# Folding two layer norms of a four-layer attention kernel into the stages behind them, and making the last layer's first low-rank product from two tiles

## The chip, the cores and the metric

One Trainium2 chip, 8 cores. Every core runs the same program on one of eight batch elements; nothing is exchanged between cores. The metric is the time of the slowest core in device microseconds. TensorE multiplies into PSUM, VectorE and ScalarE compute from PSUM and SBUF, GpSimd computes from SBUF alone, and the SyncE queue issues nearly all transfers. Everything is synchronised by semaphores that the program writes out by hand.

## The reference

Each core takes `x` (128 tokens by 256 channels, fp32) and a context of the same shape through four layers: a non-local block, an attention with instance norm, a transformer block with self-attention, cross-attention and a feed-forward part, and a recurrent block. What matters here is the third layer and the head of the fourth:

```
h   = x + attn_self(layernorm(x) * ln1_s + ln1_b) @ w_ao + b_ao
q   = (layernorm(h) * ln2_s + ln2_b) @ w_q + b_q
h2  = h + attn_cross(q, context) @ w_co + b_co
h3  = h2 + gelu((layernorm(h2) * ln3_s + ln3_b) @ w1 + b1) @ w2 + b2
xa  = layernorm(h3) * ln1_w + ln1_b                       # the fourth layer
sx  = concat([state - xa[:1], xa[:-1] - xa[1:]])
xxx = tanh((xa + sx * maa_x) @ maa_w1)                    # 256 -> 5 * 32
xm  = xa + sx * (maa_stack + xxx @ maa_w2)                # five mixes
```

Scores are `(q @ k) / 4 * mask - 10000 * (1 - mask)`, with 16 heads of 16 channels. A layer norm subtracts the row's mean and divides by its standard deviation.

## The kernel before

There are no loops over tiles: one core's activations are one tile of 128 tokens, kept token-major (tokens on partitions, 256 channels along a row) for norms and residuals, and channel-major (two halves of 128 channels, tokens along a row) for the projections. The program of each engine is one straight list of instructions in the order of the source, so an instruction that waits holds up everything behind it on its engine. All weights are loaded by SyncE at the start; the counter `late_in` says that the last ten transfers have landed.

TensorE's list has gaps filled by `keep_warm(n, bank)`, n matmuls of a zero tile (128x256, bf16), whose results nobody reads.

A layer norm is `ln(i, x, ...)` on VectorE: statistics (`bn_stats`, `bn_aggr`), then a square root on ScalarE (`ln_scale`), the reciprocal and the normalised tile XH on VectorE, two transposes on TensorE (`turn_ln`), and scale and shift while the two halves are copied out as LNT, one by ScalarE and one by VectorE. `ln_done(i)` is TensorE's wait for both. i is 0 ahead of self-attention, 1 ahead of cross-attention, 2 ahead of the feed-forward part, 3 and 4 in the last layer.

`attention(a)` (a = 0 self, 1 cross) projects the queries, computes scores in four groups of four heads, masks them on VectorE (`masked`), adds the fill (`filled` on VectorE for groups 0 and 3, `fills` on GpSimd for 1 and 2), takes maxima, exponentiates on ScalarE (16 heads, one instruction each), transposes, copies out (`copied`), weights the values (`context`), scales by the sums into CT2, and adds two matmuls with WO into the bank AO_BANK, which already holds the residual. The counter `ct_ready` releases these two.

The feed-forward part is 16 matmuls of 128x128 with W1, gelu with bias b1 from PSUM (eight instructions of ScalarE), and 8 matmuls of 128x256 with W2 on top of the residual X4B. Then, in the last layer, LNT and its neighbour by one token (LNX holds one more column in front, filled by two small copies from ENC) give SX, and `shifted` makes XI = xa + sx * maa_x, which TensorE multiplies by maa_w1 (MW1).

Of the kernel before, what the change touches and what calls it, by code (L numbers as in the profile page):

```python
# [8 lines left out]
F32 = mybir.dt.float32  # L9
# [7 lines left out]
P = 128  # L17
# [34 lines left out]
AO_BANK = 3  # L52
# [8 lines left out]
LATE = 10  # L61

# [25 lines left out]
def four_layers(nc, first, cols, rows, kv_mask, bits, enc, masks, wh, wo, w_ff1, w_ff2, w3, maa_w1, maa_w2, td_w1, td_w2,  # L88
                sel, gather, out):
    with ExitStack() as stack:  # L90
# [44 lines left out]
        def rv(name):  # L135
# [11 lines left out]
        cell_act = sb("cell_act", [P, 8])  # L147
        X0S = sb("X0S", [P, N])
# [27 lines left out]
        SD = sb("SD", [P, 2, 128])  # L176
        XM = sb("XM", [P, N])
# [20 lines left out]
        XH = sb("XH", [P, 5, N])  # L198
# [1362 lines left out]
```

## Time and profile before

| | |
|---|---|
| median of 3 runs | 121.92 us (121.42 to 122.06) |
| the profiled execution | 121.76 us |
| its span, slowest core (core 6) | 120.0 us |
| span of the other cores | 117.8 to 119.7 us |
| busy share PE, DVE, ACT, POOL | 89%, 64%, 55%, 20% |
| granted TensorE clock, core 6 | 1.000 |

The span is the time from a core's first to its last instruction; 1.76 us of the measured time lie around it. PE's busy share holds the `keep_warm` matmuls (35.7 us of its 106.5). The clock is given as a share of 2.4 GHz. PE, DVE, ACT, POOL and SP are TensorE, VectorE, ScalarE, GpSimd and SyncE.

### The profile page before, as it was taken

Reading aid. Unit: us, or ns where it says so; the run is one execution under the profiler, and the core shown is the slowest. Engines: PE = TensorE matmul, PEld = TensorE weight load, DVE = VectorE, ACT = ScalarE, POOL = GpSimd, SP = SyncE. Lnnn points to the kernel's source line nnn. Section 1 sums busy time; section 2 is a strip of 40 time slices with the busy share of each in tenths; the row PEclk is TensorE's granted clock in tenths of the full one; section 3 lists DMA queues with packets and bytes.
Section 4 is the critical chain, followed back from the end, with each engine's and each line's share of the span. In section 5 each row is a group of like instructions: output and inputs, shape, how many; then the busy total and the mean of one; then the engine's idle time right before and its main releaser. Section 6 shows DMA issues by size and latency. Waiting matters only on the chain.

```text
span 120.0 us, 2472 instructions; the slowest of 8 cores (117.8 to 120.0 us)
## 1 busy us (share of the span) xinstructions
PE 106.5 (89%) x942; PEld 74.8 (62%) x942; DVE 76.2 (64%) x206; ACT 66.0 (55%) x184; POOL 24.3 (20%) x49
## 2 busy tenths in 40 slices
PE   6959989999999797879888889899899999998790
PEld 4835635554367475545665547698677999575480
DVE  4028869988276657995659993400739599953732
ACT  2202187888865218997365987675284733231560
POOL 4001203323840502500006200000006419100000
PEclk9999999999999999999999999999999999999999
DMA  2176899999996100000000000000000000000001
GB/s 85 25 188 168 230 306 299 305 326 304 360 311 273 54 2 0 0 0 5 0 0 0 0 5 0 0 0 0 5 0 0 0 5 8 0 0 0 0 0 44
DMA packets 4094, 9.93 MB, mean 83 GB/s; under 512 B 1041, under 2 KB 2674, under 8 KB 3698
## 3 DMA queue, kind: packets, MB, share of 16 engines
q1 hardware_dynamic: 4072, 9.77, 26.1%
q8 instruction: 7, 0.11, 0.4%
q14 instruction: 5, 0.04, 0.1%
q10 hardware_dynamic: 10, 0.00, 0.0%
HBM read 9.64 MB, written 0.13 MB: 81 GB/s over the span
## 4 chain that ended last, share of the span: by engine, by line
PE 62%; DVE 17%; ACT 8%; DMA 6%; issue 3%; POOL 1%; SPq 1%; DVEq 0%; POOLq 0%; ACTq 0%
PE PS L1015 9%; DMA fst<-in_first_dram 6%; ACT AREA L542 4%; PE PS L1131 4%; PE PS L1145 4%; PE PS L1326 3%; PE PS L1373 3%; PE PS L1332 3%; DVE XH L771 2%; DVE AREA L790 2%; PE PS L1003 2%; DVE NMX L802 2%; PE PS L1270 2%; PE PS L1307 2%; PE PS L1103 2%
## 5 line engine op out<-in xcount | busy, mean ns | idle before, releaser
L1015 PE MATMUL PS<-FILLER 128*128 128x256 bf16 x246 | 35.7, 282 | 1.6 <-POOL FILLER L367 0.9
L1015 PEld LDWEIGHTS PS<-FILLER 128*128 128x128 bf16 x246 | 23.0, 101 | 9.0 <-issue 2.5
L542 ACT ACTIVATE AREA<-AREA,NMX 128x128 f32<-128x128 f32 x32 | 12.4, 390 | 1.8 <-DVE NMX L802 1.8
L689 DVE TENSOR_REDUCE NMX<-PS 128x2 f32<-128x512 f32 x16 | 10.3, 683 | 1.0 <-PE PS L1103 0.9
L497 ACT ACTIVATE AREA<-PS 128x512 f32<-128x512 f32 x16 | 9.0, 596 | 2.3 <-PE PS L1131 2.0
L410 POOL TENSOR_TENSOR AREA<-AREA,FILL 128x512 f32<-128x512 f32 x4 | 5.0, 1269 | 20.8 <-DVE AREA L790 20.8
L1293 PE MATMUL PS<-IDENT,AREA 128*128 128x128 f32 x32 | 5.2, 285 | 1.9 <-ACT AREA L542 1.8
L790 DVE SCALAR_TENSOR_TENSOR AREA<-PS,MASKS 128x512 f32<-128x512 f32 x8 | 5.5, 686 | 1.6 <-PE PS L1252 1.5
L431 POOL TENSOR_TENSOR WORK<-WORK,SX 128x256 f32<-128x256 f32 x2 | 1.4, 723 | 24.4 <-ACT WORK L578 24.4
L542 ACT ACTIVATION_READ_ACCUMULATOR AREA<-AREA,NMX 128x1 f32 x32 | 6.1, 190 | 0.0
L525 ACT ACTIVATE LNX<-PS,col 128x128 f32<-128x128 f32 x5 | 2.3, 458 | 6.6 <-PE PS L1209 6.6
L1293 PEld LDWEIGHTS PS<-IDENT,AREA 128*128 128x128 f32 x32 | 3.4, 141 | 4.0 <-ACT AREA L542 4.0
L802 DVE TENSOR_REDUCE NMX<-AREA 128x4 f32<-128x512 f32 x8 | 5.5, 684 | 0.5 <-POOL AREA L410 0.4
L1131 PE MATMUL PS<-QS,KS 64*128 64x256 bf16 x32 | 5.5, 272 | 0.2 <-ACT QS L491 0.2
L1103 PE MATMUL PS<-KS,QS 64*128 64x256 bf16 x32 | 5.0, 271 | 0.3 <-ACT QS L483 0.2
L1252 PE MATMUL PS<-KT,QT 32*128 32x128 f32 x64 | 4.0, 320 | 1.1 <-ACT QT L531 0.9
L875 DVE COPY LNX<-ENC 128x2 f32<-128x2 f32 x2 | 0.2, 168 | 7.4 <-PE PS L1332 7.4
L1145 PE MATMUL PS<-AREA,VV 128*32 128x256 f32 x64 | 4.9, 390 | 0.0
L914 DVE TENSOR_TENSOR_SCAN AREA<-WORK,PS 128x512 f32<-128x512 f32 (+1 forms) x5 | 4.8, 990 | 0.0
L1252 PEld LDWEIGHTS PS<-KT,QT 32*128 32x128 f32 x64 | 2.6, 182 | 2.7 <-issue 2.5
L471 ACT ACTIVATE KS<-PS,col 128x512 bf16<-128x512 f32 x3 | 2.0, 690 | 4.1 <-PE PS L1030 4.1
L1131 PEld LDWEIGHTS PS<-QS,KS 64*128 64x128 bf16 x32 | 1.8, 94 | 3.7 <-ACT AREA L497 1.8
(275 smaller groups left out, 225.8 us busy)
## 6 DMA issues: line engine op xcount, KB each, us to landing
W<-in_w_ff_dram SPq DMA_DIRECT2D x2, 1024.0 KB, 14.6
W<-in_w_dram SPq DMA_DIRECT2D x1, 2048.0 KB, 16.1
WH<-in_wh_dram SPq DMA_DIRECT2D x2, 768.0 KB, 13.3
SEL<-in_sel_dram SPq DMA_DIRECT2D x1, 704.0 KB, 16.7
row<-in_rows_dram SPq DMA_DIRECT2D x1, 640.0 KB, 15.5
WO<-in_wo_dram SPq DMA_DIRECT2D x1, 512.0 KB, 16.6
BITS<-in_bits_dram SPq DMA_DIRECT2D x2, 192.0 KB
fst<-in_first_dram SPq DMA_DIRECT2D x1, 256.0 KB, 2.9
```

Of the source, the lines that this page charges most:

```text
L410: g.tensor_tensor(SM[:, a, hs, :], SM[:, a, hs, :], FILL[:, a, :].unsqueeze(1).to_broadcast([P, 4, C]), ALU.add).then_inc(sc_filled, 1)
L497: s.activation(PT[:, h, :, :], pair(3 + h % 2), ACT.Exp, scale=float(D1) ** -0.5).then_inc(t_exp, 1)
L542: last = s.activation(SM[:, a, h, :], SM[:, a, h, :], ACT.Exp, bias=NMX2[:, a, h:h + 1], accum_out=RS2[:, a, n:n + 1])
L689: v.tensor_reduce(NMX[:, :, h], pair(h % 3), AX.X, ALU.max, negate=True).then_inc(s_max, 1)
L790: v.scalar_tensor_tensor(out=SM[:, a, 4 * k:4 * k + 4, :], in0=PS[:, 4 * (k % 2):4 * (k % 2) + G, 0:C], scalar=float(D2) ** -0.5, in1=MASK ...
L802: v.tensor_reduce(NMX2[:, a, 4 * k:4 * k + 4], SM[:, a, 4 * k:4 * k + 4, :], AX.X, ALU.max, negate=True).then_inc(sc_nmax, 1)
L1015: mm(pair(bank)[:, 0, :].rearrange("p (r n) -> p r n", r=2), FILLER[:, :], FILLER[:, :].unsqueeze(1).to_broadcast([P, 2, P]), start=True, ...
L1103: last = mm(PS[:, h % 3, q * N:(q + 1) * N], QS[r:r + ROWS1, m, q * 128:(q + 1) * 128], KS[r:r + ROWS1, m, :], start=True, stop=True)
L1131: last = mm(PS[:, 3 + h % 2, k * N:(k + 1) * N], KS[r:r + ROWS1, m, k * 128:(k + 1) * 128], QS[r:r + ROWS1, m, :], start=True, stop=True)
L1145: last = mm(PS[32 * i:32 * i + 32, 6 + j % 2, (j // 2) * N:(j // 2 + 1) * N], VV[:, k, VC * h:VC * h + 32], PT[:, h, k, :], start=(k == 0) ...
L1252: last = mm(PS[:, 4 * (t % 2) + g, 0:C], QT[32 * g:32 * g + 32, a, t, :], KT[32 * g:32 * g + 32, a, t // 2, :], start=True, stop=True)
L1293: last = tr(PS[:, bank, g * C:(g + 1) * C], SM[:, a, 4 * k + g, :], IDENT[:, :])
```

## The change

**Norms 1 and 2** are folded. The mean is taken off beforehand: GpSimd makes a centred residual (`residual_centred`, X2BC and X3BC) and a WO whose rows have mean zero (`wo_centred`, WOC, from row means that ScalarE accumulates). While TensorE adds the attention's output into AO_BANK, it also makes the centred sum channel-major, from the same CT2 (banks XT_BANK), so that there is nothing to transpose: ScalarE and VectorE copy it out with the scale `ln2_s` or `ln3_s`. The division by the standard deviation comes later. For cross-attention it is the scalar of `masked`, and the bias of the queries is multiplied by the deviation (two matmuls of LQ with a diagonal tile DIAG). For the feed-forward part, VectorE multiplies the product with W1 by 1/deviation, spread over partitions by a matmul (RSDB), before the gelu, which now reads SBUF. The shifts `ln2_b` and `ln3_b` become biases: four matmuls ahead of norm 0 (into LQ), and 16 matmuls with W1 as the stationary side and one column of `ln3_b` as the moving side (FB), inside cross-attention in the place of eight `keep_warm`.

**The last layer**: xa + sx * maa_x is a sum of xa and its shifted view, so GpSimd makes two versions of maa_w1 (MWAB), and TensorE multiplies both tiles (8 matmuls for 4); XI is gone. A table load of ScalarE (Exp) stands ahead of the copy-out of norm 3 instead of behind it, SELU behind the two Tanh instead of ahead, the two ENC copies ahead of the wait for the feed-forward part instead of behind it.

Semaphores of the first layer are merged without a change of order. The diff, cut to its core (indentation shortened):

```
+    for e in range(2):
+        last = g.tensor_scalar(DBQ[:, e, :], IDENT[:, :], BQS[:, e:e + 1], None, ALU.mult)
+    last.then_inc(dbq_ready, 1)
...
+    def residual_centred(a, to, x):
+        g.tensor_scalar(to, x[:, :], BMV[:, a, 0:1], MB[:, a:a + 1], ALU.subtract, ALU.add).then_inc(centred_ready, 1)
+    def wo_centred(a):
+        pool.wait_ge(row_means, a + 2)
+        for c in range(2):
+            last = g.tensor_scalar(WOC[:, a, c, :], WO[:, a, c, :], WOM[:, a, c:c + 1], None, ALU.add)
+        last.then_inc(centred_ready, 1)
+    pool.wait_ge(biased, 1)
+    pool.wait_ge(ln_var, 1)
+    pool.wait_ge(row_means, 1)
+    residual_centred(0, X2BC, X2B)
+    wo_centred(0)
     pool.wait_ge(fill_ready, 1)
     fills(0)
+    wo_centred(1)
+    pool.wait_ge(res_copied, 1)
+    g.tensor_tensor(X3B[:, :], XN[:, :], rv("b_co"), ALU.add).then_inc(res_ready, 1)
+    pool.wait_ge(res_ready, 1)
+    residual_centred(1, X3BC, X3B)
     fills(1)
-    pool.wait_ge(xi_ready, 2)
+    pool.wait_ge(late_in, 16 * LATE)
+    for c in range(2):
+        step(g.tensor_scalar(MWAB[:, 1, c, :], MW1[:, c, :], cv("maa_x", c), None, ALU.mult))
+        g.tensor_tensor(MWAB[:, 0, c, :], MW1[:, c, :], MWAB[:, 1, c, :], ALU.subtract).then_inc(mwab_ready, 1)
+    pool.wait_ge(sx_ready, 1)
...
+    act.wait_ge(rows_b_in, 16)
+    for i, name in enumerate(("b_ao", "b_co")):
+        last = s.activation(JUNK[:, i, :], rv(name), ACT.Copy, scale=-1.0 / N, accum_out=MB[:, i:i + 1])
+    last.then_inc(row_means, 1)
     def ln_scale(i):
-        s.activation(VEP[:, i:i + 1], BMV[:, i, 1:2], ACT.Sqrt, bias=(eps if i < 4 else eps_of_double)[:, :]).then_inc(ln_std, 1)
+        if i == 1:
+            s.activation(VEP[:, i:i + 1], BMV[:, i, 1:2], ACT.Sqrt, scale=float(D2), bias=eps_16[:, :]).then_inc(ln_std, 1)
+        else:
+            s.activation(VEP[:, i:i + 1], BMV[:, i, 1:2], ACT.Sqrt, bias=(eps if i < 4 else eps_of_double)[:, :]).then_inc(ln_std, 1)
+    def ln_folded(i, name):
+        act.wait_ge(ln_tr, i + 1)
+        s.activation(LNT[:, i, 0, :], PS[:, XT_BANK[0], 0:C], ACT.Copy, scale=cv(name)).then_inc(ln_act, 1)
+        ln_scale(i)
+        if i == 1:
+            s.activation(XN[:, :], PS[:, AO_BANK, 0:N], ACT.Copy).then_inc(res_copied, 1)
     def ln_turned(i, names):
+        if i == 3:
+            s.activation(cell_act[:, 7:8], eps[:, :], ACT.Exp)
...
-            s.activation(QT[:, a, 2 + par, :], PS[:, 5, 0:C], ACT.Identity, scale=cv("parity", par),
-                         bias=cv(("bq_self", "bq_cross")[a], 2 + par)).then_inc(qt_act, 1)
+            if a == 0:
+                s.activation(QT[:, a, 2 + par, :], PS[:, 5, 0:C], ACT.Identity, scale=cv("parity", par),
+                             bias=cv("bq_self", 2 + par)).then_inc(qt_act, 1)
+            else:
+                s.activation(QT[:, a, 2 + par, :], PS[:, 5, 0:C], ACT.Copy, scale=cv("parity", par)).then_inc(qt_act, 1)
...
+    act.wait_ge(folded_mm, FOLDED_MM["query_bias"])
+    s.activation(LQ[:, :], PS[:, 1, 0:N], ACT.Copy, scale=float(D2) ** -0.5).then_inc(lq_ready, 1)
+    act.wait_ge(wo_in, 16)
+    for a in range(2):
+        for c in range(2):
+            last = s.activation(JUNK[:, 2 + 2 * a + c, :], WO[:, a, c, :], ACT.Copy, scale=-1.0 / N, accum_out=WOM[:, a, c:c + 1])
+        last.then_inc(row_means, 1)
     attention(0)
-    ln_turned(1, ("ln2_s", "ln2_b"))
+    ln_folded(1, "ln2_s")
     attention(1)
-    ln_turned(2, ("ln3_s", "ln3_b"))
+    ln_folded(2, "ln3_s")
-        act.wait_ge(ff_mm, o // 2 + 1)
-        s.activation(HF[:, o, :], PS[:, 4 + o // 2, (o % 2) * C:(o % 2 + 1) * C], ACT.Gelu_apprx_tanh,
-                     bias=cv("b1", o)).then_inc(ff_act, 1)
...
+        step(v.bn_stats(BST[:, i, :], x))
+        v.memset(cell[:, i:i + 1], 0.0)
+        v.bn_aggr(BMV[:, i, :], BST[:, i, :]).then_inc(ln_var, 1)
+        dve.wait_ge(ln_tr, i + 1)
+        v.tensor_scalar(LNT[:, i, 1, :], PS[:, XT_BANK[1], 0:C], cv(name, 1), None, ALU.mult).then_inc(ln_dve, 1)
+        dve.wait_ge(ln_std, i + 1)
+        if scaled:
+            step(v.reciprocal(RSD[:, i:i + 1], VEP[:, i:i + 1]))
+            v.tensor_scalar(DIAG[:, i - 1, :], IDENT[:, :], RSD[:, i:i + 1], None, ALU.mult).then_inc(ln_hat, 1)
+        else:
+            v.tensor_scalar(DIAG[:, i - 1, :], IDENT[:, :], VEP[:, i:i + 1], None, ALU.mult).then_inc(ln_hat, 1)
+            step(v.reciprocal(RSD[:, i:i + 1], VEP[:, i:i + 1]))
-            v.tensor_scalar(QT[:, a, par, :], PS[:, 4, 0:C], cv("parity", par), cv(("bq_self", "bq_cross")[a], par),
-                            ALU.mult, ALU.add).then_inc(qt_dve, 1)
+            if a == 0:
...
-            v.scalar_tensor_tensor(out=SM[:, a, 4 * k:4 * k + 4, :], in0=PS[:, 4 * (k % 2):4 * (k % 2) + G, 0:C], scalar=float(D2) ** -0.5,
+            v.scalar_tensor_tensor(out=SM[:, a, 4 * k:4 * k + 4, :], in0=PS[:, 4 * (k % 2):4 * (k % 2) + G, 0:C],
+                                   scalar=RSD[:, 1:2] if a else float(D2) ** -0.5,
...
     attention(0)
-    ln(1, after_attention, ("ln2_s", "ln2_b"),
-       lambda: v.tensor_tensor(X3B[:, :], after_attention, rv("b_co"), ALU.add).then_inc(res_ready, 1))
+    ln_folded(1, after_attention, "ln2_s", False)
     attention(1)
-    ln(2, after_attention, ("ln3_s", "ln3_b"),
-       lambda: v.tensor_tensor(X4B[:, :], after_attention, rv("b2"), ALU.add).then_inc(res_ready, 1))
+    ln_folded(2, after_attention, "ln3_s", True)
+    dve.wait_ge(folded_mm, FOLDED_MM["deviations"])
+    step(v.tensor_copy(RSDB[:, :], PS[:, 2, 0:C]))
+    for j in range(FF // N):
+        dve.wait_ge(ff_mm, j + 1)
+        v.tensor_tensor(U[:, 2 * j:2 * j + 2, :], half(4 + j, 0), RSDB[:, :].unsqueeze(1).to_broadcast([P, 2, C]),
+                        ALU.mult).then_inc(ff_scaled, 1)
+        if j == 0:
+            v.tensor_tensor(X4B[:, :], after_attention, rv("b2"), ALU.add).then_inc(res_ready, 1)
+    dve.wait_ge(enc_in, 16)
+    for i in range(2):
+        v.tensor_copy(LNX[:, 3 + i, :, 0:1], ENC[:, :, 1 - i:2 - i])
...
-        keep_warm((20, 14, 14, 14, 14)[i], 5)
+        if i == 0:
+            pe.wait_ge(dbq_ready, 1)
+            pe.wait_ge(cleared, 3)
+            for c in range(2):
+                mm(PS[:, 1, 0:N], cv("ln2_b", c).to_broadcast([P, P]), weight(3, c), start=(c == 0), stop=False)
+            for e in range(2):
+                last = mm(PS[:, 1, e * P:(e + 1) * P], ONESF[:, :], DBQ[:, e, :], start=False, stop=(e == 1))
+            last.then_inc(folded_mm, 1)
+        keep_warm((14, 14, 14, 14, 14)[i], 5)
-            last = tr(PS[:, TURN_BANK[c], 0:C], XH[:, i, c * 128:(c + 1) * 128], IDENT[:, :])
+            last = tr(PS[:, TURN_BANK[c], 0:C], XH[:, max(i - 2, 0), c * 128:(c + 1) * 128], IDENT[:, :])
...
+        else:
+            pe.wait_ge(lq_ready, 1)
+            pe.wait_ge(ln_hat, 2)
+            query_bias(0)
+        if a == 1:
+            query_bias(1)
+                pe.wait_ge(*((res_copied, 1) if a else (lq_ready, 1)))
...
-        keep_warm((0, 8)[a], 3)
+        if a == 1:
+            pe.wait_ge(late_in, 16 * LATE)
+            for o in range(FF // P):
+                for c in range(2):
+                    last = mm(PS[:, 0, N + o:N + o + 1], W1[:, c, o * P:(o + 1) * P], cv("ln3_b", c), start=(c == 0), stop=(c == 1))
+            last.then_inc(folded_mm, 1)
...
+        pe.wait_ge(centred_ready, max(CENTRED[k] for k in (("residual_self", "wo_self"), ("residual_cross", "wo_cross"))[a]))
-        last.then_inc(ao_mm, 1)
+            if c == 1:
+                last.then_inc(ao_mm, 1)
+            for e in range(2):
+                if c == 0:
+                    mm(PS[:, XT_BANK[e], 0:C], block_of((X2BC, X3BC)[a], e), IDENT[:, :], start=True, stop=False)
+                last = mm(PS[:, XT_BANK[e], 0:C], block_of(WOC[:, a, c, :], e), CT2[:, a, c, :], start=False, stop=(c == 1))
+        last.then_inc(ln_tr, 1)
...
-    turn_ln(1)
-    turn_ln(2)
-    pe.wait_ge(res_ready, 2)
-    mm(PS[:, 0, 0:N], IDENT[:, :], X4B[:, :], start=True, stop=False)
-    pe.wait_ge(late_in, 16 * LATE)
+        if o == 2:
+            pe.wait_ge(ln_hat, 3)
+            mm(PS[:, 2, 0:C], ONESF[:, :], DIAG[:, 1, :], start=True, stop=True).then_inc(folded_mm, 1)
+    pe.wait_ge(res_ready, 2)
+    mm(PS[:, 0, 0:N], IDENT[:, :], X4B[:, :], start=True, stop=False)
...
-    keep_warm(15, 5)
-    for c in range(2):
-        pe.wait_ge(xi_ready, c + 1)
-        last = mm(PS[:, 0, 0:C], MW1[:, c, 0:128], XI[:, c, :], start=(c == 0), stop=(c == 1))
-    last.then_inc(tanh_mm, 1)
-    for c in range(2):
-        last = mm(PS[0:DM, 2, 0:C], MW1[:, c, 128:160], XI[:, c, :], start=(c == 0), stop=(c == 1))
-    last.then_inc(tanh_mm, 1)
-    keep_warm(2, 5)
+    keep_warm(4, 5)
+    pe.wait_ge(mwab_ready, 2)
+    pe.wait_ge(ln_act, 4)
+    pe.wait_ge(ln_dve, 4)
+    for to, ns in ((PS[:, 0, 0:C], slice(0, P)), (PS[0:DM, 2, 0:C], slice(P, NF * DM))):
+        for c in range(2):
+            mm(to, MWAB[:, 0, c, ns], LNT[:, 3, c, :], start=(c == 0), stop=False)
+            last = mm(to, MWAB[:, 1, c, ns], LNX[:, 3, c, 0:C], start=False, stop=(c == 1))
```

On TensorE, the end of self-attention and the start of cross-attention. In these names CT is CT2, MN is X2BC, KS is WOC, SQ is DIAG and SD is LQ. Before:

```order
L1307 MATMUL PS<-WO,CT 128x256 x2
L1015 MATMUL PS<-FILLER 128x256 x14
L1209 MATMUL PS<-IDENT,XH 128x128 x2
L1015 MATMUL PS<-FILLER 128x256 x4
L1222 MATMUL PS<-LNX,WH 128x128 x4
```

The same place on TensorE, of the changed kernel, up to the first query bias:

```order
L1443 MATMUL PS<-WO,CT 128x256
L1448 MATMUL PS<-IDENT,MN 128x128
L1449 MATMUL PS<-CT,KS 128x128
L1448 MATMUL PS<-IDENT,MN 128x128
L1449 MATMUL PS<-CT,KS 128x128
L1443 MATMUL PS<-WO,CT 128x256
L1449 MATMUL PS<-CT,KS 128x128 x2
L1123 MATMUL PS<-FILLER 128x256 x4
L1338 MATMUL PS<-LNX,WH 128x128 x2
L1345 MATMUL PS<-SQ,SD 128x128
```

Four narrow matmuls now stand between the two with WO, two behind them, and the transposes are gone.

On TensorE, inside cross-attention, between the last scores and the context. Before:

```order
L1252 MATMUL PS<-KT,QT 128x128 x4
L1015 MATMUL PS<-FILLER 128x256 x8
L1293 MATMUL PS<-IDENT,AREA 128x128 x4
L1015 MATMUL PS<-FILLER 128x256 x4
L1293 MATMUL PS<-IDENT,AREA 128x128 x4
L1286 MATMUL PS<-X3B,IDENT 128x256
```

And the same stretch of TensorE in the changed kernel, where W is W1 and col holds `ln3_b`:

```order
L1392 MATMUL PS<-col,W 128x1 x16
L1426 MATMUL PS<-IDENT,AREA 128x128 x4
L1123 MATMUL PS<-FILLER 128x256 x4
L1426 MATMUL PS<-IDENT,AREA 128x128 x4
L1419 MATMUL PS<-X3B,IDENT 128x256
```

Sixteen matmuls with one moving column stand where eight fillers stood, ahead of the transposes of the first group.

On GpSimd, from the residual of self-attention to the fills of cross-attention, in the changed kernel (KS is WOC, EX is X3BC); before, only the rows on X2B, V and AREA were there:

```order
L441 TENSOR_TENSOR X2B<-X,row 128x256
L447 TENSOR_TENSOR V<-VE,row 128x8x16 x2
L452 TENSOR_SCALAR MN<-X2B,BMV,MB 128x256
L458 TENSOR_SCALAR KS<-WO,WOM 128x256 x2
L436 TENSOR_TENSOR AREA<-AREA,FILL 128x512 x2
L458 TENSOR_SCALAR KS<-WO,WOM 128x256 x2
L470 TENSOR_TENSOR X3B<-XN,row 128x256
L452 TENSOR_SCALAR EX<-X3B,BMV,MB 128x256
```

Three instructions moved in ahead of the fills of self-attention, and two (the second WOC) right behind them; X3B came over from VectorE.

## Rows read from the trace of the kernel before

**Rows 1.** Spans and mean granted clock, the slowest core.

```profile
core 6: 120.0 us, clock 1.000
```

**Rows 2.** Chain of waits, norm 1: start, length in us, what.

```profile
55.88 1.20 PE PS L1307 x4
...
57.10 0.43 DVE BST L766
...
59.94 1.13 PE PS L1222 x8
```

**Rows 3.** TensorE's timeline in cross-attention: start, us, operation, in brackets the idle time before.

```profile
65.29 1.05 PE L1015 MATMUL PS<-FILLER 128*128 128x256 bf16 x8
66.37 0.66 PE L1293 MATMUL PS<-IDENT,AREA 128*128 128x128 f32 x4
...
69.46 0.66 PE L1293 MATMUL PS<-IDENT,AREA 128*128 128x128 f32 x4 [0.45 <-ACT AREA L542]
...
71.00 0.65 PE L1293 MATMUL PS<-IDENT,AREA 128*128 128x128 f32 x4
...
72.22 0.43 PE L1270 MATMUL PS<-AREA,V 128*32 128x128 f32 x8
72.57 1.24 PE L1307 MATMUL PS<-WO,CT 128*128 128x256 f32 x4
```

**Rows 4.** Chain of waits, the feed-forward part and the start of norm 3.

```profile
76.81 3.69 PE PS L1326 x32
80.49 3.47 PE PS L1332 x16
...
83.99 0.24 DVE LNX L875 x2
```

**Rows 5.** Timeline of TensorE's weight loads, around two matmuls of 16 columns.

```profile
107.00 0.30 PEld L1392 LDWEIGHTS PS<-SEL,AREA 128*128 128x128 f32 x2
107.22 0.73 PEld L1455 LDWEIGHTS PS<-W,AREA 128*128 128x128 f32 x4
```

**Rows 6.** VectorE's timeline: the last fill of self-attention, two copies of cross-attention.

```profile
50.30 0.68 DVE L796 TENSOR_TENSOR AREA<-AREA,FILL 128x512 f32<-128x512 f32 x1
...
69.55 1.29 DVE L820 COPY AREA<-PS 128x512 f32<-128x512 f32 x2
```

**Rows 7.** VectorE's timeline in the last layer: the same sum alone and beside GpSimd.

```profile
91.73 0.43 DVE L889 TENSOR_TENSOR WORK<-WORK,LNX 128x256 f32<-128x256 f32 x1
...
92.71 1.00 DVE L889 TENSOR_TENSOR WORK<-WORK,LNX 128x256 f32<-128x256 f32 x1
```

**Rows 8.** GpSimd's timeline.

```profile
32.48 1.23 POOL L401 TENSOR_SCALAR XN<-XM,MOM 128x256 f32<-128x256 f32 x1
...
39.24 0.72 POOL L415 TENSOR_TENSOR X2B<-X,row 128x256 f32<-128x256 f32 x1 [4.71 <-DVE X L761]
...
47.17 2.50 POOL L410 TENSOR_TENSOR AREA<-AREA,FILL 128x512 f32<-128x512 f32 x2 [6.37 <-DVE AREA L790]
...
92.71 0.72 POOL L431 TENSOR_TENSOR WORK<-WORK,SX 128x256 f32<-128x256 f32 x1
```

**Rows 9.** ScalarE's timeline at the start of self-attention.

```profile
43.65 0.46 ACT L531 ACTIVATE QT<-PS,col 128x128 f32<-128x128 f32 x1 [1.71 <-PE PS L1222]
44.89 0.37 ACT L536 ACTIVATE KT<-PS,col 128x128 f32<-128x128 f32 x1 [0.78 <-PE PS L1229]
...
45.62 1.28 ACT L537 ACT_TABLE_LOAD   x1
```

**Rows 10.** Chain of waits, the head of the last layer.

```profile
88.01 0.54 PE PS L1340 x4
88.55 0.56 PE PS L1343 x4
89.10 0.32 PE PS L1015 x2
89.43 0.68 PE PS L1351 x16
```

More of the change, by code:

```diff
@@ L61 @@
 LATE = 10
+FIRST_MM = {name: i + 1 for i, name in enumerate(("pg", "k", "mt", "th", "at", "y", "v", "q"))}
+FIRST_ACT = dict(mt=1, th=2, at=3)
+FOLDED_MM = dict(query_bias=1, ff_bias=2, deviations=3)
+CENTRED = dict(residual_self=1, wo_self=2, wo_cross=3, residual_cross=4)
 COLS = {}
@@ L147, in four_layers @@
         cell_act = sb("cell_act", [P, 8])
+        eps_16 = sb("eps_16", [P, 1])
+        ONESF = sb("ONESF", [P, P])
+        BQS = sb("BQS", [P, 2])
+        DBQ = sb("DBQ", [P, 2, P])
+        MB = sb("MB", [P, 2])
+        WOM = sb("WOM", [P, 2, 2])
+        RSDB = sb("RSDB", [P, C])
+        FB = sb("FB", [P, FF // P])
         X0S = sb("X0S", [P, N])
@@ L176, in four_layers @@
         SD = sb("SD", [P, 2, 128])
+        X2BC, X3BC, LQ = (x[:, :, :].rearrange("p q n -> p (q n)") for x in (MN, EX, SD))
+        DIAG = SQ
+        WOC = KS[:, :, :].rearrange("p m n -> p (m n)").bitcast(F32).rearrange("p (a c n) -> p a c n", a=2, c=2)
         XM = sb("XM", [P, N])
@@ L574, in _ @@
             s.activation(TXB[:, :], PS[0:DM, 2, 0:C], ACT.Tanh).then_inc(tanh_ready, 1)
+            for e in range(2):
+                last = s.activation(SELU[:, e, :], SEL[:, 0, :], ACT.Copy, scale=cv("u", e))
+            last.then_inc(selu_ready, 1)
             for i, f in enumerate((MIX_R, MIX_G)):
@@ L770, in ln @@
                 step(v.reciprocal(RSD[:, i:i + 1], VEP[:, i:i + 1]))
[L771 removed]
+                v.tensor_scalar(XH[:, max(i - 2, 0), :], x, BMV[:, i, 0:1], RSD[:, i:i + 1], ALU.subtract, ALU.mult).then_inc(ln_hat, 1)
                 if meanwhile:
@@ L871, in shifted @@
                                            op0=ALU.mult, op1=ALU.add).then_inc(done, 1)
-            dve.wait_ge(enc_in, 16)
-            for i in range(2):
-                v.tensor_copy(LNX[:, 3 + i, :, 0:1], ENC[:, :, 1 - i:2 - i])
             ln(3, PS[:, 0, 0:N], ("l3ln1_s", "l3ln1_b"),
@@ L1039, in _ @@
                 last = mm(PS[:, 0, j * 128:(j + 1) * 128], CTX[:, j * 128:(j + 1) * 128], part_of("w_pg"), start=True, stop=True)
-            last.then_inc(pg_mm, 1)
-            mm(PS[:, 4, 0:N], part_of("wk"), CTX, start=True, stop=True).then_inc(k_mm, 1)
+            last.then_inc(first_mm, 1)
+            mm(PS[:, 4, 0:N], part_of("wk"), CTX, start=True, stop=True).then_inc(first_mm, 1)
             keep_warm(9, 7)
@@ L1061, in _ @@
             pe.wait_ge(mrow_in, 32)
-            mm(PS[:, 3, N:N + 1], row[0:1, P:2 * P], ONES[:, 0:1], start=True, stop=True).then_inc(v_mm, 1)
+            mm(PS[:, 3, N:N + 1], row[0:1, P:2 * P], ONES[:, 0:1], start=True, stop=True).then_inc(first_mm, 1)
             keep_warm(2, 7)
             pe.wait_ge(x1_ready, 1)
-            mm(PS[:, 5, N:2 * N], part_of("wq"), X1[:, :], start=True, stop=True).then_inc(q_mm, 1)
+            mm(PS[:, 5, N:2 * N], part_of("wq"), X1[:, :], start=True, stop=True).then_inc(first_mm, 1)
             pe.wait_ge(bits_in, 16)
@@ L1222, in of_queries, with query_bias @@
                         last = mm(PS[:, 4 + e, 0:C], block_of(weight(3 * a, c), e), LNT[:, a, c, :], start=(c == 0),
-                                  stop=(c == 1))
-                    last.then_inc(qe_mm, 1)
+                                  stop=(c == 1 and a == 0))
+                    if a == 0:
+                        last.then_inc(qe_mm, 1)
+                def query_bias(e):
+                    mm(PS[:, 4 + e, 0:C], block_of(LQ, e), DIAG[:, 0, :], start=False, stop=True).then_inc(qe_mm, 1)
                 def of_keys(e):
```

94 lines of the change are left out of this document (57 added, 37 removed).

## The prediction

> **What bounds the kernel now.** I read the spans first: the slowest core takes 120.0 us at the full TensorE clock [rows 1], so nothing here is explained by a clock that falls. The execution behind these rows took 121.76 us, 0.16 under the median of 121.92. Next I read the chain of waits. It runs through all engines: a chain of short dependent steps, not one full engine. Around norm 1 the reader is to see the shape that the change attacks: the two matmuls with WO begin at 55.88 and are done at 57.08, VectorE starts its statistics at 57.10, and the projections of the queries begin at 59.94 [rows 2]. For 2.86 us TensorE has nothing real to do. Norm 2 looks the same: WO from 72.57 to 73.81 [rows 3], W1 at 76.81, 3.0 us later [rows 4]. Last I read TensorE's timeline between the two norms. There ScalarE's exponentials set the pace, and TensorE waits for them: the third group's transposes start at 69.46 after 0.45 us of idleness [rows 3]. So TensorE has slack in this stretch, but not much, and the change puts work there.
>
> **Prices.** A 128-column fp32 matmul in a row of such costs 3.69/16 = 0.23 us, one of 256 columns 3.47/8 = 0.43 [rows 4]; the trace has two records for each.
>
> **Norm 1.** From 55.88: WO's first half 0.43, four narrow matmuls 0.92, WO's second half 0.43. The second half waited for CT2 before (two times 0.43 took 1.20); now its operand is there first. Statistics can start at about 57.85, 0.75 later than before. Two more narrow matmuls, 0.46, run beside them. VectorE needs some 0.65 for both statistics, then copies its half out with about 0.4, and TensorE projects at 58.95 instead of 59.94: 1.0 earlier. ScalarE's half, its square root and VectorE's diagonal fit behind: the bias matmul is due 0.46 after the start of projections, and root and diagonal take about that. The two bias matmuls cost 0.46 on TensorE. The mask now reads its scalar per partition; I allow 0.1 for two of them on the path. Net **-0.45**. The X3B sum went to GpSimd, which has 3 us for it and X3BC (0.72 and 1.23 by [rows 8]) before it is asked for a fill.
>
> **The sixteen one-column matmuls.** Their moving side is nothing, but each loads 128x128 fp32 weights, twice. The nearest rows are matmuls of 16 columns: two loads begin at 107.00 and the next pair at 107.22, 0.11 each [rows 5]. 32 loads make 3.5 us, where eight fillers held 65.29 to 66.37 [rows 3]. All times here are those of before; norm 1's gain moves all alike. TensorE is free at 68.8, then come transposes 0.45, fillers 0.45, transposes 0.45, residual 0.43: the third transposes start at 70.6 instead of 69.46, and the fourth at 71.85 instead of 71.00. VectorE is squeezed too: its first copy can't start before 69.4, where it stood at 68.6, and with copies of 0.64 [rows 6] and three short ones between them the last copy ends 1.0 late, and with it the last context (72.22 before). **+1.0**. From below the bound is 0, if loads without a moving side overlap better than those rows: at 0.06 each the block would end at 67.2, and the 0.45 us waits and the fillers would swallow it. From above it is 1.2. I take 1.0, by the row it is nearest to.
>
> **Norm 2** repeats norm 1 with no query bias: 3.07 us from WO to W1 where it was 4.17 (72.64 to 76.81): **-1.1**. Then what was hidden comes out: X4B's matmul, 0.43, stood in the wait for the copy-out and now stands between W1 and W2, and the matmul that spreads the deviations takes 0.23: **+0.66**. The scaling on VectorE (four of about 0.4) and the eight gelu run beside the W1 matmuls; only the last pair comes after them, and W2 reads it more than 2 us later. Costed at nothing; if the cover were gone, it would be 0.4 plus 0.7.
>
> **GpSimd beside VectorE.** `wo_centred(1)` stands right behind the fills of self-attention, which end at 49.67 (47.17 + 2.50, [rows 8]). VectorE wants to start `filled(3)` at 50.30 [rows 6], a sum of two SBUF tiles, and from there its list is the path to the end of self-attention. Such a sum took 0.43 us alone, and 1.00 when a GpSimd sum of 0.72 began with it at 92.71 [rows 7, 8]: it waited for GpSimd to finish. How long one WOC instruction takes no row shows: 0.72 is a sum of two tiles, 1.23 a subtract and multiply with two scalars [rows 8]. It has one scalar and one operation, so I take the middle, 0.98: it ends at 50.65, **+0.35**; the bounds are 0.1 (0.72) and 0.6 (1.23). The Trainium skill says why, in "SBUF — State Buffer", section "Who interferes with whom": a VectorE instruction with two SBUF inputs contends with a GpSimd instruction that reads SBUF, and who comes first keeps the shared ports for the whole instruction. By that, the trace agrees with its 1.00 us.
>
> The first WOC pair and X2BC run between 40.8 and about 45.8. They meet `filled(0)`, whose follower waits for scores anyway, and are over before the fill at 47.17. Nothing.
>
> **ScalarE in self-attention** gets LQ and four accumulating copies, about 2.3 us, between the copy-out of norm 0 (done at 41.9) and QT at 43.65. QT slips to about 44.2, but the next in line, KT, waits until 44.89 [rows 9], so it is hidden; without that gap it would cost 0.5. TensorE ahead of norm 0 gets 1.3 us for six fillers of 0.11; its idle 0.7 us takes it but for **+0.05**.
>
> **Last layer.** The two ENC copies leave the chain, 0.24 with overlap [rows 4]: **-0.15**. The transposes end at 86.38. The Exp table load, 1.28 us [rows 9], now begins when the root ends at 85.1 and ends at 86.4: the copy-out starts 0.1 late, and TensorE begins at about 87.1 instead of 88.01. But it has eight matmuls of 0.23 instead of four, done at 88.9, and the mixes, which it issued at 89.43 behind two fillers [rows 10], start at about 89.05: **-0.35**. The shift, 0.9 us earlier at the start, is nearly eaten by the doubled product, because TensorE takes its list in order and the mixes stand behind all eight.
>
> **Sum**: -0.45 + 1.0 - 1.1 + 0.66 + 0.35 + 0.05 - 0.15 - 0.35 = 0.0. Against 121.76 that is 121.8, and 121.9 beside the median. Two norms give 2 us back, and weights, GpSimd and uncovered matmuls take as much.
>
> **Rivals.**
> - *The one-column matmuls are hidden.* The waits of 0.45 us ahead of two transposes and twelve fillers speak for it, the load distance of 0.11 against. It takes the 1.0 out: 120.9.
> - *The clock falls (slower).* For 3.5 us TensorE streams next to nothing. No row has such a stretch; fillers keep the clock at 1.000 [rows 1], and the change takes eight of them away just there. If it falls from 2.4 to 1.2 GHz at the end of the block, the 2.2 us of transposes, fillers and residual behind it double: +2.0, 123.9. It decides from the first transposes behind the block that take twice their time. The Trainium skill, "TensorE: Matmul & The Clock Gate", Part 1, has the throttled clock as the default that activity lifts.
> - *GpSimd costs more.* If `filled(3)` is passed over by both WOC instructions, or the first pair is late for the fill at 47.17, another 0.9: 122.8. Against it: at 92.71 VectorE had its turn after one GpSimd instruction.
> - *The folding gives more than I have*, because the XT matmuls overlap VectorE's statistics better: 0.6 less, 121.3 or under. Against it stands the price of ten more matmuls.
>
> **How the numbers follow.** Forecast 0.42, hidden matmuls 0.25, clock 0.13, GpSimd 0.12, more from the folding 0.08. A measurement tells about 0.5% from no change, that is 121.3 and 122.5. The second and last case make faster 0.33, clock and GpSimd slower 0.25, and the forecast the same 0.42. The forecast's own range is 121.3 to 122.4 (the bounds of GpSimd's price and 0.3 for the steps around the norms). For 8 in 10 the range goes from 120.8, just under the hidden case, to 123.2, leaving out most of the clock's.
>
> **What would show it.** After the change: WO to projections about 3.1 us at both norms; a block of one-column matmuls 3.5 us long, and the third transposes right behind a busy TensorE instead of an idle one; `filled(3)` of self-attention at over 0.9 us; W1 to W2 with 0.66 us between; mixes 0.35 us earlier after norm 3. I am wrong if the block is much shorter than 3 us, if the clock row is under 1, or if the matmuls with WO wait for GpSimd's WOC.

## The result, and the profile after

The changed kernel takes 125.28 us (median of 4 runs, 124.51 to 126.38), the kernel before 121.86 beside it: a ratio of 1.029, interval 1.025 to 1.033. It is slower by 3.4 us, outside the predicted range. The profiled execution took 124.81 us, 3.05 more than the one of before.

All ratios compare undisturbed executions, those within 1.5% of a kernel's fastest, which trims the slow end of a kernel whose clock falls for different lengths, so the median of all its executions stands beside them.

First the spans and clocks of the changed kernel:

```profile
core 2: 123.0 us, clock 0.972
core 3: 120.7 us, clock 0.986
core 5: 120.4 us, clock 0.986
```

Before, the slowest core stood at 1.000 [rows 1]. After, no core in any of the four executions has more than 0.986. So the next question is where the clock is missing. The table by stretches for core 2 (length, TensorE's busy time and records, granted clock) says it:

```profile
60.00:66.77 6.77, 5.94 (x67) 1.00 0.00 0
66.77:73.60 6.83, 6.83 (x32) 0.50 0.01 2
73.60:80.00 6.40, 5.93 (x65) 1.00 0.00 0
```

For 6.83 us the clock stands at half, 1.2 GHz, and at 2.4 GHz on both sides. TensorE's timeline of the same core shows what it did before and meanwhile, to be read against [rows 3]:

```profile
64.32 0.50 PE L1380 MATMUL PS<-KT,QT 32*128 32x128 f32 x8
64.92 5.33 PE L1392 MATMUL PS<-col,W 128*128 128x1 f32 x32
70.11 1.09 PE L1426 MATMUL PS<-IDENT,AREA 128*128 128x128 f32 x4
71.00 1.06 PE L1123 MATMUL PS<-FILLER 128*128 128x256 bf16 x4
71.85 1.06 PE L1426 MATMUL PS<-IDENT,AREA 128*128 128x128 f32 x4
72.70 1.04 PE L1419 MATMUL PS<-X3B,IDENT 128*128 128x256 f32 x2
73.56 0.63 PE L1426 MATMUL PS<-IDENT,AREA 128*128 128x128 f32 x4
...
76.06 0.43 PE L1403 MATMUL PS<-AREA,V 128*32 128x128 f32 x8
76.41 0.70 PE L1443 MATMUL PS<-WO,CT 128*128 128x256 f32 x2
```

The block of one-column matmuls is not 3.5 us long but 5.33: the clock falls 1.85 us after its start, at 66.77, and what is left of the block goes at half speed. Behind it a group of four transposes takes 1.09 where it took 0.66. The idle time ahead of the third transposes is gone; they start at 73.56 (69.46 before, [rows 3]). The last contexts and WO follow 3.84 us later than before.

The cores do not lose the clock at the same moment. On cores 3 and 5, which stand at 0.986, the block is 3.78 and 3.73 us long, so the clock falls only at its very end, and the third transposes start 7.0 us behind its start, against 8.64 on core 2. The time of the kernel is that of the slowest core, so the earliest falls decide.

The chain of waits around norm 1, norm 2, the feed-forward part and the last layer (start, length, what), the answers to [rows 2], [rows 4] and [rows 10]:

```profile
55.92 0.63 PE PS L1443 x2
...
57.91 0.43 DVE BST L859
...
58.94 0.68 PE PS L1338 x4
...
64.92 5.33 PE PS L1392 x32
...
79.46 1.13 PE PS L1463 x8
80.59 0.22 PE PS L1461 x2
80.81 2.68 PE PS L1463 x24
83.49 0.43 PE PS L1468 x2
83.93 3.47 PE PS L1471 x16
87.42 0.43 DVE BST L845
...
92.48 0.68 PE PS L1490 x16
```

A ledger from the starts in both profiles (core 2 after, core 6 before), after minus before:

| stretch | after | before | difference in it | predicted |
|---|---|---|---|---|
| up to WO of norm 1 | 55.92 | 55.88 | +0.04 | +0.05, and +0.35 for GpSimd |
| WO to the block (the fillers before) | 64.92 | 65.29 | -0.41 | -0.45 |
| block to WO of norm 2 | 76.41 | 72.57 | +4.21 | +1.0 |
| WO of norm 2 to W1 | 79.46 | 76.81 | -1.19 | -1.1 |
| W1 to W2 | 83.93 | 80.49 | +0.79 | +0.66 |
| W2 to the mixes | 92.48 | 89.43 | -0.39 | -0.50 |
| sum | | | +3.05 | 0.0 |

Behind the mixes nothing changes. One row decides the case: the block.

Last, GpSimd and VectorE where the prediction expected a collision. First GpSimd's timeline, then VectorE's:

```profile
47.20 2.51 POOL L436 TENSOR_TENSOR AREA<-AREA,FILL 128x512 f32<-128x512 f32 x2 [2.25 <-DVE AREA L887]
49.69 2.13 POOL L458 TENSOR_SCALAR KS<-WO,WOM 128x256 f32<-128x256 f32 x2
```

```profile
50.35 0.68 DVE L894 TENSOR_TENSOR AREA<-AREA,FILL 128x512 f32<-128x512 f32 x1
```

`filled(3)` starts at 50.35 and takes 0.68, as before [rows 6]. It is GpSimd that pays: this pair of WOC instructions takes 2.13, the first pair took 1.83. The four by themselves (shortest, median, longest in ns, first and last start):

```profile
L458 POOL TENSOR_SCALAR KS<-WO,WOM x4: 917/930/1232, 43.1 to 50.6; 128x256 f32<-128x256 f32 x4
```

### The profile page after: what moved, and what is told of

The parts are those of the page before. It is cut to its first block, busy times and chain, and to the rows that moved or that the text cites. A ratio compares the mean times of both kernels' runs of the same rounds, so it can differ in the third digit from the quotient of the medians.

```text
span 123.0 us, 2557 instructions; the slowest of 8 cores (120.4 to 123.0 us)
## 1 busy us (share of the span) xinstructions
PE 111.0 (90%) x961; PEld 81.6 (66%) x961; DVE 76.5 (62%) x210; ACT 68.5 (56%) x198; POOL 35.8 (29%) x64
## 4 chain that ended last, share of the span: by engine, by line
PE 68%; DVE 15%; DMA 6%; ACT 5%; issue 3%; POOL 1%; SPq 1%; DVEq 0%; POOLq 0%; ACTq 0%
PE PS L1123 8%; DMA fst<-in_first_dram 6%; PE PS L1392 4%; PE PS L1239 4%; PE PS L1253 4%; PE PS L1463 3%; PE PS L1512 3%; DVE AREA L887 3%; PE PS L1471 3%; PE PS L1426 3%; PE PS L1111 2%; DVE NMX L900 2%; PE PS L1403 2%; PE PS L1211 2%; PE PS L1338 2%
## 5 line engine op out<-in xcount | busy, mean ns | idle before, releaser
L1123 PE MATMUL PS<-FILLER 128*128 128x256 bf16 x191 | 29.5, 288 | 1.9 <-POOL FILLER L386 0.9
L1123 PEld LDWEIGHTS PS<-FILLER 128*128 128x128 bf16 x191 | 18.0, 103 | 8.2 <-issue 2.3
L1426 PE MATMUL PS<-IDENT,AREA 128*128 128x128 f32 x32 | 5.9, 317 | 0.9 <-ACT AREA L614 0.9
L918 DVE COPY AREA<-PS 128x512 f32<-128x512 f32 x6 | 4.0, 686 | 4.1 <-PE PS L1426 4.1
L1426 PEld LDWEIGHTS PS<-IDENT,AREA 128*128 128x128 f32 x32 | 4.6, 171 | 2.3 <-ACT AREA L614 1.9
L1392 PEld LDWEIGHTS PS<-col,W 128*128 128x128 f32 x32 | 5.2, 260 | 0.3 <-DVE AREA L887 0.3
L1392 PE MATMUL PS<-col,W 128*128 128x1 f32 x32 | 5.3, 301 | 0.1
L1463 PE MATMUL PS<-LNX,W 128*128 128x128 f32 x32 | 4.0, 277 | 0.5 <-ACT LNX L583 0.5
L458 POOL TENSOR_SCALAR KS<-WO,WOM 128x256 f32<-128x256 f32 x4 | 4.0, 1002 | 1.0 <-ACT AREA L632 1.0
```

Source lines behind the costliest of these rows:

```text
L1123: mm(pair(bank)[:, 0, :].rearrange("p (r n) -> p r n", r=2), FILLER[:, :], FILLER[:, :].unsqueeze(1).to_broadcast([P, 2, P]), start=True, ...
L1392: last = mm(PS[:, 0, N + o:N + o + 1], W1[:, c, o * P:(o + 1) * P], cv("ln3_b", c), start=(c == 0), stop=(c == 1))
L1426: last = tr(PS[:, bank, g * C:(g + 1) * C], SM[:, a, 4 * k + g, :], IDENT[:, :])
L1463: last = mm(PS[:, 4 + o // 2, (o % 2) * C:(o % 2 + 1) * C], W1[:, c, o * P:(o + 1) * P], LNT[:, 2, c, :], start=(c == 0), stop=(c == 1))
```

## The experiments

The theory after the result: the block costs some 1.0 to 1.4 us of load time, and some 3 us because the clock falls in it. The rival: the loads themselves are the cost, whatever the clock does, or the clock falls because eight fillers are gone.

**The products left out.** In the changed kernel the sixteen matmuls go and the eight fillers come back. This leaves the product of `ln3_b` with W1 out of the bias.

```diff
-                    for o in range(FF // P):
-                        for c in range(2):
-                            last = mm(PS[:, 0, N + o:N + o + 1], W1[:, c, o * P:(o + 1) * P], cv("ln3_b", c), ...)
-                    last.then_inc(folded_mm, 1)
+                keep_warm((0, 8)[a], 3)
```

> The changed kernel without its sixteen one-column matmuls, the eight fillers back in their place; FB is b1 alone, so the part of the feed-forward bias that comes from ln3_b is left out. Theory: the whole loss sits in that block (its loads and the clock that falls in it). The rest of the change then shows its own net: from the changed trace, first exponentials 0.5 us earlier, norm 2 1.0 earlier, the feed-forward part 0.8 longer, the ENC copies 0.15 and the head of the last layer 0.25 earlier, in sum -1.1 us: ratio 0.991, clock 1.000. Rival, the clock falls or time is lost elsewhere in the change: ratio over 1.01.

Measured: 120.88 us, ratio 0.9917 (0.9891 to 0.9943), in the profiled execution clock 1.000 on seven cores and 0.996 on one. TensorE's timeline has the old waits again:

```profile
65.04 1.05 PE L1122 MATMUL PS<-FILLER 128*128 128x256 bf16 x8
...
69.14 0.66 PE L1422 MATMUL PS<-IDENT,AREA 128*128 128x128 f32 x4 [0.45 <-ACT AREA L614]
```

Without the block the kernel is 1.0 us under the one before: the block costs the whole loss of 3.4 us and that gain as well.

**The same loads, with something streamed.** Each of the sixteen matmuls streams its column 128 times over, into columns that nobody reads. The result is the same.

```diff
-  last = mm(PS[:, 0, N + o:N + o + 1], W1[...], cv("ln3_b", c), ...)
+  last = mm(PS[:, 0, N + o:N + o + 128], W1[...], cv("ln3_b", c).to_broadcast([P, 128]), ...)
```

> The changed kernel, with each of the sixteen matmuls streaming 128 equal columns instead of one (later ones overwrite the surplus; the results stay). The weight loads are the same 32. Theory of the clock: with columns streaming it stays at 2.4 GHz, the block takes 32 times 0.111 = 3.55 us instead of 5.33, all behind it runs at full rate: ratio 1.00 (0.99 to 1.005), so about 1.0 us of the loss is load time and 2.5 to 3 us clock. Rival, the loads themselves are slow beside streaming or the clock falls by the weight loads: block over 4.5 us, ratio as the changed kernel's 1.029.

Measured: 122.08 us, ratio 1.0031 (1.0009 to 1.0053), clock 0.996 to 1.000. Its timeline (core 3, which starts the block latest; the others start it between 62.87 and 65.28, and all take 3.84):

```profile
65.93 3.84 PE L1392 MATMUL PS<-col,W 128*128 128x128 f32 x32
69.61 0.60 PE L1426 MATMUL PS<-IDENT,AREA 128*128 128x128 f32 x4
...
71.35 0.60 PE L1426 MATMUL PS<-IDENT,AREA 128*128 128x128 f32 x4
```

More work, and 2.5% less time. The number of loads, their place and the missing fillers are as in the changed kernel; only the streamed columns differ, and the clock holds. Against the kernel without the block this is 1.14% of the time before, 1.4 us (about 1.0 to 1.8 by the two intervals): the load time, with the third transposes 5.42 us behind the start of the block instead of 4.10. The other 2.56%, 3.1 us (about 2.5 to 3.7), is the clock. The rival that the loads alone cost it is out.

**The block alone, in the kernel before.** Sixteen one-column matmuls in place of the eight fillers; their results are not used.

```diff
-                keep_warm((0, 8)[a], 3)
+                if a == 1:
+                    pe.wait_ge(late_in, 16 * LATE)
+                    for o in range(FF // P):
+                        for c in range(2):
+                            mm(PS[:, 0, N + o:N + o + 1], W1[...], cv("ln3_b", c), ...)
```

> The kernel before, with the sixteen one-column matmuls (results unused) in place of its eight fillers: this part of the change alone. Theory: clock down to 1.2 GHz inside the block on every core, for 3.4 or 6.8 us, the block over 4.5 us, ratio 1.030 to 1.037 (the context 4.3 us late, less what the exponentials, 0.5 us later here than in the changed kernel, hide). Rival, the loss needs the norms' fillers to be gone too (28 fewer fillers around the norms): clock 1.000 and ratio about 1.008.

Measured: 126.31 us, ratio 1.0348 (1.0321 to 1.0374), in the profiled execution clocks 0.959 to 0.986.

```profile
64.56 5.87 PE L1264 MATMUL PS<-col,W 128*128 128x1 f32 x32
70.29 1.09 PE L1297 MATMUL PS<-IDENT,AREA 128*128 128x128 f32 x4
```

4.2 us by the ratio from the block alone, without any folding: it does not need the rest of the change.

**The fillers alone taken away**, in the kernel before, and nothing in their place.

```diff
-                keep_warm((0, 8)[a], 3)
```

> The kernel before with the eight fillers removed and nothing in their place: TensorE idles about 1 us there. Theory (what TensorE does for 3.5 us counts, not the lack of eight fillers): clock 1.000, ratio 0.998 to 1.003. Rival, the missing fillers are what lowers the clock: clock under 0.99 and ratio 1.01 to 1.02.

Measured: 122.33 us, ratio 1.0024 (1.0001 to 1.0047). The time came as expected, but I was wrong that the clock is not touched: in the profiled execution cores 3 and 5 stand at 0.986. On core 5, which is not the slowest, it falls behind the idle time where the fillers stood:

```profile
65.42 0.63 PE L1292 MATMUL PS<-IDENT,AREA 128*128 128x128 f32 x4 [1.21 <-ACT AREA L542]
...
66.87 1.12 PE L1292 MATMUL PS<-IDENT,AREA 128*128 128x128 f32 x4 [0.38 <-ACT AREA L542]
```

So the fillers did hold this stretch on some cores, and the rival was right in part. In 10 of the 12 executions one to three of the eight cores stood at 0.986 or lower; with the block it is every core, every time. The 0.3 us of the ratio may be too little for their loss: it leaves out two executions, of 124.99 and 126.62 us, in which one core went down to 0.972 and 0.959.

**The products in pieces.** Two ahead of the wait for norm 1, two ahead of the first scores, two ahead of the third, eight where the block stood, two ahead of the second transposes; all but the eight stand for fillers of their place (ahead of the third scores, for three of the five); once with 128 streamed columns and once with one.

```diff
+            def products(os):
+                for o in os:
+                    for c in range(2):
+                        last = mm(PS[:, 0, N + o:N + o + 128], W1[...], cv("ln3_b", c).to_broadcast([P, 128]), ...)
...
+                if a == 1:
+                    pe.wait_ge(late_in, 16 * LATE)
+                    products([0])
                 ln_done(a)
...
+                        if a == 1 and t == 2:
+                            products([2])
...
+                    products([3, 4, 5, 6])
```

> The changed kernel with its sixteen bias products kept in full (each streams the bias column 128 times over), but not in one block: two ahead of the wait for norm 1, two ahead of the first scores, two ahead of the third scores, eight where the block stood and two ahead of the second transposes, in the place of the fillers that stood there. Theory (the block cost 1.0 us of loads and some 3.3 us of clock): both go, since each slot's fillers took nearly as long as its products; 0.990 to 0.995 of the time before, clock 1.00 on every core, like the kernel without the products (0.9917). Rival (the products cost their load time wherever they stand, because TensorE is the bound of cross-attention): 0.999 to 1.004, like the wide block.

> As spread128, but each product streams one column only, as in the change. Theory (it is the unbroken stretch of weight loads with almost nothing streamed that loses the clock): pieces of 0.44 us between real matmuls keep it, the clock stays at 1.00 on most cores, 0.990 to 0.998 of the time before; the piece of eight (1.8 us) is where a core could still lose it. Rival (one-column matmuls as such lower the clock, in whatever pieces): clock under 0.99 on every core and 1.015 to 1.03 of the time before.

Measured with 128 columns: 120.66 us, ratio 0.9892 (0.9856 to 0.9929), clock 0.996 to 1.000. The load time is hidden too: the kernel computes everything, and its time can't be told from that of the one without the products. It is 1.1% faster than the kernel before.

```profile
65.15 2.05 PE L1336 MATMUL PS<-col,W 128*128 128x128 f32 x16
67.04 0.60 PE L1437 MATMUL PS<-IDENT,AREA 128*128 128x128 f32 x4
67.48 0.61 PE L1336 MATMUL PS<-col,W 128*128 128x128 f32 x4
...
69.25 0.66 PE L1437 MATMUL PS<-IDENT,AREA 128*128 128x128 f32 x4 [0.30 <-ACT AREA L614]
```

Measured with one column: 124.07 us, the median of 13 executions, against 121.99 before, which is 1.7% more; the ratio 1.0095 (1.0036 to 1.0155) rests on the three fastest of them. In the profiled execution, of 124.71 us, the clocks are 0.958 to 0.986. By its clocks, and by its median, this is the rival's case, not mine; the ratio of the fastest alone lies between the two. Its table by stretches, core 1:

```profile
60.00:65.20 5.20, 4.49 (x56) 1.00 0.00 0
65.20:68.60 3.40, 3.40 (x16) 0.50 0.00 0
```

The clock is at half from the start of the piece of eight, right behind the scores and five fillers. So the theory that the stretch has to be unbroken has fallen.

**Fillers among the products.** The changed kernel's block, and one filler behind every second product.

```diff
                             last = mm(PS[:, 0, N + o:N + o + 1], W1[...], cv("ln3_b", c), ...)
+                        keep_warm(1, 3)
```

> The changed kernel with its block of sixteen one-column matmuls as it is, and one filler matmul (256 columns) behind every second of them, eight in all, the number that the change had taken out. The pieces of spread1 had been separate and still lost the clock, so the theory is now: what counts is not that the block is unbroken but how little of its time anything is streamed. With the fillers among the loads the clock holds: the block takes 3.6 + 8 x 0.11 = 4.4 us, 0.9 us more than the wide block, and the kernel 1.008 to 1.012 of the time before with the clock at 1.00 on most cores. Rival (one-column matmuls lower the clock whatever stands between them): clock 0.96 to 0.985 on every core and 1.03 to 1.045 of the time before.

Measured: 125.52 us, the median of six executions from 123.49 to 129.18, against 121.69 before, which is 3.1% more. The ratio 1.0183 (1.0131 to 1.0235) rests on the two fastest and leaves open whether the loss is over 2%. In the profiled execution, of 125.93 us, the clocks are 0.956 to 0.986. Core 5's timeline:

```profile
64.23 0.61 PE L1392 MATMUL PS<-col,W 128*128 128x1 f32 x4
64.70 0.27 PE L1123 MATMUL PS<-FILLER 128*128 128x256 bf16 x1
64.81 0.50 PE L1392 MATMUL PS<-col,W 128*128 128x1 f32 x4
...
65.28 0.70 PE L1392 MATMUL PS<-col,W 128*128 128x1 f32 x4
```

The third group of four records already takes 0.70 instead of 0.50: eight fillers among the products don't keep the clock. My second form of the theory missed as well. What has stood through all runs is the comparison at equal loads: one column streamed, the clock falls on every core, in a block, in pieces and with fillers between; 128 columns streamed, it holds.

**The two halves of the change.** The last layer's edits alone, in the kernel before; and the norms alone, which is the kernel in pieces with the old last layer.

```diff
-            shifted(XI, 0, "maa_x", xi_ready)
...
-            keep_warm(15, 5)
-            for c in range(2):
-                pe.wait_ge(xi_ready, c + 1)
-                last = mm(PS[:, 0, 0:C], MW1[:, c, 0:128], XI[:, c, :], start=(c == 0), stop=(c == 1))
+            keep_warm(4, 5)
+            for to, ns in ((PS[:, 0, 0:C], slice(0, P)), (PS[0:DM, 2, 0:C], slice(P, NF * DM))):
+                for c in range(2):
+                    mm(to, MWAB[:, 0, c, ns], LNT[:, 3, c, :], start=(c == 0), stop=False)
+                    last = mm(to, MWAB[:, 1, c, ns], LNX[:, 3, c, 0:C], start=False, stop=(c == 1))
```

> The kernel before with the edits at the last layer alone: its first low-rank product made from the normalised tile and the shifted view with two weights prepared on GpSimd, the row starts copied ahead of the norm, the Exp table asked for ahead of the normalised tile, the weights of the last sums made behind the two tanhs. Theory (the prediction's terms, as the trace of the changed kernel has them: 0.15 and 0.24 us less): 0.4 us less, 0.996 to 0.998 of the time before. Rival (the two shares do not stand without the folded norms, for instance because the table load then comes last): 0.999 to 1.001.

> As spread128, with the last layer as in the kernel before: the two folded norms and the scaled feed-forward alone, their bias products wide and in pieces. Theory (the prediction's terms without the block: norm 1 -0.45, norm 2 -1.1, feed-forward +0.66, TensorE ahead of norm 0 at most +0.05, and nothing for GpSimd): -0.84 us, 0.992 to 0.995 of the time before, clock at 1.00. Rival (the gain of spread128 comes mostly from the last layer, which alone gave 0.6 us): 0.997 to 1.000.

Measured, last layer: 121.31 us, ratio 0.9948 (0.9921 to 0.9975), 0.63 us less (0.31 to 0.96); norms: 121.27 us, 0.9945 (0.9917 to 0.9973), 0.67 us less (0.33 to 1.01). Together 1.30, and the kernel with both has 1.32. Within these intervals they add up, and neither leans on the other.

**The table load behind the tile.** As the kernel in pieces, 128 columns, with the Exp load where it was before.

```diff
                 ln_scale(i)
-                if i == 3:
-                    s.activation(cell_act[:, 7:8], eps[:, :], ACT.Exp)
...
             ln_turned(3, ("l3ln1_s", "l3ln1_b"))
+            s.activation(cell_act[:, 7:8], eps[:, :], ACT.Exp)
```

> As spread128, with ScalarE's load of the Exp table put back behind the normalised tile, where the kernel before had it. Theory (ahead of it the load makes the first half of the normalised tile 0.1 to 0.2 us late): 0.001 less than spread128. Rival (behind it the load is late for the first tanh, which follows the tile sooner now): 0.001 to 0.003 more than spread128.

Measured: 120.70 us, ratio 0.9893 (0.9851 to 0.9934) beside 0.9892. The times can't tell them apart. ScalarE's timeline shows why so little is at stake; here the load runs beside the eight matmuls:

```profile
84.99 0.46 ACT L592 ACTIVATE LNX<-PS,col 128x128 f32<-128x128 f32 x1 [1.31 <-PE PS L1324]
85.46 1.28 ACT L643 ACT_TABLE_LOAD   x1
...
86.87 0.26 ACT L646 ACTIVATE TX<-PS 128x128 f32<-128x128 f32 x1
```

The tile is earlier, and the first tanh waits for the load instead. From the end of the square root to the mixes it is 3.99 us here (83.68 to 87.67) and 4.08 with the load ahead (84.36 to 88.44).

## Why the prediction was wrong

**The failed step is the term of the sixteen one-column matmuls.** I had +1.0 with bounds of 0 and 1.2; it measured +4.2 in the profile. The load time in it was sized nearly right: 1.4 us (about 1.0 to 1.8) by the wide block, with the third transposes 5.42 us behind the block's start where my own steps gave 5.3. What I left out of the term was the clock, 3.1 us.

**The clock stood among the rivals, with too small a chance and too small a price.** I gave it 0.13 and +2.0, and so 123.9, which the range cut off. The price was too small because I let the clock fall at the end of the block. On the slowest core it fell inside it, at 66.77, and the block itself grew from 3.7 us (65.93 to 69.61 in the wide one) to 5.2 (64.92 to 70.11), 1.5 us that I did not count. Behind the block, up to the third transposes, half the clock cost 1.7 us (3.45 for 1.74 in the wide one), which +2.0 covers. On cores 3 and 5 the clock did fall at the block's end, and their third transposes came 1.6 us later behind the block's start than in the wide one: the price fits them, but the slowest core sets the time. My sign to look for, transposes at nearly twice their time, was right: 1.09 for 0.66.

The chance was the larger mistake. No row of the kernel before has a stretch of loads without streaming, and I took that as evidence of neither kind. But the rows had an argument for it: this kernel fills every wait with fillers, its clock is at 1.000, and the edit both takes eight of them and puts in work that streams sixteen columns in 3.5 us. The Trainium skill, in "TensorE: Matmul & The Clock Gate", Part 1, holds that the throttled clock is the default and that activity releases it; the trace of the changed kernel agrees, with 0.50 from 66.77 to 73.60, and so does the wide block, which differs by streamed columns alone and stays at 0.996 or above.

**GpSimd beside VectorE: the term failed in its effect.** I had priced a WOC instruction at 0.98; they measured 0.92 to 1.23, mean 1.00, and the first of the second pair ended at about 50.6, near my 50.65 and behind the start of `filled(3)` at 50.35. But `filled(3)` was not held: +0.35 became 0. GpSimd's second instruction took 1.23 instead of 0.92. By the rule in the Trainium skill, "SBUF — State Buffer", section "Who interferes with whom", the one that comes first keeps the shared ports, and VectorE should have waited; the rows here show the opposite, 0.68 us for VectorE as before. The rows at the last layer, a 1.00 beside a GpSimd sum [rows 7, 8], repeat after the change and still stand. The two cases differ in GpSimd's instruction, a sum of two tiles there and one tile with a scalar here, and in when the engines begin, together there and GpSimd 0.66 us ahead here. Whether either is the reason was not tried.

**What held.** Statistics of norm 1 at 57.91 (57.85 forecast) and the queries at 58.94 (58.95), in part by luck: the steps that I wrote down for the statistics (55.88, then 0.43, 0.92 and 0.43) end at 57.66, and the first half of WO took 0.63 where I had 0.43; norm 2 at -1.19 (-1.1), feed-forward at +0.79 (+0.66). The last two parts together gave 0.39 in the profile for 0.50 forecast, and 0.63 (0.31 to 0.96) by the ratio of the last layer alone. ScalarE's extra work in self-attention was hidden. Without the block and GpSimd my terms sum to -1.34. The kernel in pieces measured -1.32 (-0.87 to -1.76), the kernel without the products -1.01 (-0.69 to -1.33). So the gain of the change was real and of about the size forecast; one block of it lost three times as much.

## What to carry to other kernels

Before small products go into a stretch of TensorE, count what they stream, not only what they load: a group with near-empty moving sides has to be priced with the clock at half from within the group and for the work behind it, and that price belongs in the range. If the products are needed, broadcast the moving side: here the loads set the pace either way (0.12 us each with one column or with 128), and the wide block took 3.84 us against 5.33. Put them in place of fillers of about the same length. A filler group is not free to remove either: read first which waits it covers.

## What the runs showed of the hardware

- Doing more, sixteen matmuls of 128 columns for sixteen of one, made a kernel 2.5% faster.
- Fillers among one-column matmuls did not hold the clock: 0.956 to 0.986 on the eight cores, with eight fillers among 16 products.
- Behind idle waits of 1.21 and 0.38 us, where eight fillers had stood before the first, core 5 went to half its clock; core 2 of the same execution had waits of 1.21 and 0.39 and kept 1.000.
- fp32 loads of 128x128 follow each other at 0.12 us at the full clock whether one column streams between them (four in 0.47, 64.23 to 64.70, with fillers among the products) or 128 (32 in 3.68). At half the clock they are 0.21 apart (16 in 3.43, 65.20 to 68.63, one column in pieces).
- A GpSimd addition of one scalar per partition on 128x256 takes 0.92 us alone and 1.23 beside a VectorE sum of two SBUF tiles, which loses nothing (0.68 us with and without it).
